# Node transposes of a graph-network kernel: TensorE transposes replaced by two crossbar DMA transposes

## The diff under test

The TensorE transposes of n, the two ScalarE copies and the two VectorE subtractions that read them from PSUM are gone. In step 4 ScalarE writes the high f16 part of `yb` to a new tile `nhl`, with the features in two halves; in step 5 VectorE writes the low part beside it. The sync engine's queue then issues one crossbar DMA transpose for each part, from `nhl` to `hth` and `htl`. The scratch output `junk` of the score products becomes a view of `nhl`, so VectorE waits for both transposes at the start of a window. GpSimd's residual waits for the low part instead of for `yb`.

```diff
--- before.py
+++ after.py
@@ -149,7 +149,8 @@
         x1 = [sb(f"x1_{i}", [GB, D]) for i in range(SLOTS)]
         mask0 = [sb(f"mask0_{i}", [GB, P], BF16) for i in range(SLOTS)]
         scol = [sb(f"scol{i}", [2 * GB]) for i in range(SLOTS)]
-        junk = sb("junk", [2 * GB, D], BF16)
+        nhl = sb("nhl", [2, KD, GB, P], F16)
+        junk = nhl[:].rearrange("p i c b d -> p (i c b d)").bitcast(BF16).rearrange("p (n d) -> p n d", d=D)
 
 
         rl = sb("rl", [GB, P])
@@ -241,9 +242,10 @@
         eps_ok = sem("eps_ok")
         ln1_small = sem("ln1_small")
         n_ok = sem("n_ok")
-        nt_ps = sem("nt_ps")
-        h_hi = sem("h_hi")
-        h_lo = sem("h_lo")
+        n_hi = sem("n_hi")
+        n_lo = sem("n_lo")
+        hth_in = sem("hth_in")
+        htl_in = sem("htl_in")
         rb_ok = sem("rb_ok")
         ffn1_ps = sem("ffn1_ps")
         gelu_ok = sem("gelu_ok")
@@ -310,6 +312,14 @@
                 apart(sp)
                 sp.dma_start(adjin[:], grp(adj_dram, it, s)).then_inc(adj_in, 16)
 
+            def turn_n(it, k):
+
+                for i, (dst, ready, landed) in enumerate(((hth, n_hi, hth_in), (htl, n_lo, htl_in))):
+                    sp.wait_ge(ready, stage(it, k, 1, 1))
+                    apart(sp)
+                    sp.dma_start_transpose(dst[k % 2][:].rearrange("p c (b i) -> p (c b) i", i=P),
+                                           nhl[:, i].rearrange("p c b d -> p (c b d)")).then_inc(landed, 16)
+
             load_nodes(0, 0)
             load_edges(0, 0)
 
@@ -355,6 +365,8 @@
                     sp.wait_ge(l_out, group(it, q - 1, 2, 2))
                     apart(sp)
                     sp.dma_start(grp(out_dram, it, q - 1), ob[(q - 1) % 2][:]).then_inc(out_st[(q - 1) % 2], 16)
+                if has(it, k + 1):
+                    turn_n(it, k + 1)
                 for l in prepared(it, k):
                     if l + 1 < L:
                         piece(2 * l + 2)
@@ -414,7 +426,8 @@
             def ffn1(it, k, m):
                 l, h = layer(k), k % 2
                 if m == 0:
-                    pe.wait_ge(h_lo, stage(it, k, 2, 2))
+                    pe.wait_ge(hth_in, stage(it, k, 16, 16))
+                    pe.wait_ge(htl_in, stage(it, k, 16, 16))
                     if isinstance(it, int) and it == 0 and k % SLOTS == 0:
                         pe.wait_ge(w_ok, 2 * l + 2)
                 if m >= HB or has(it, k - 1):
@@ -501,12 +514,6 @@
                         turn_probs(e1, pt_ps)
                     if step >= 2 and has(it, k):
                         ffn2(it, k, step - 2)
-                    if step == 4 and has(it, k + 1):
-                        pe.wait_ge(n_ok, stage(it, k + 1, 1, 1))
-                        for c, ps in enumerate(psG):
-                            for b in range(GB):
-                                last = pe.transpose(ps[:, b * P:(b + 1) * P], yb[:, b, c * P:(c + 1) * P], ident[:])
-                            last.then_inc(nt_ps, 1)
 
                 for l in prepared(it, k):
                     hidden_bias(l)
@@ -599,13 +606,13 @@
                     if step == 2 and phase == 1 and has_group(it, q - 1):
                         act.wait_ge(l_low, group(it, q - 1, 2, 2))
                         act.activation(ea[:], ea[:], ACT.Exp).then_inc(l_ea, 1)
+                    if step == 4 and has(it, k + 1):
+                        act.wait_ge(n_ok, stage(it, k + 1, 1, 1))
+                        act.activation(nhl[:, 0].rearrange("p c b d -> p b c d"),
+                                       yb[:].rearrange("p b (c d) -> p b c d", d=P), ACT.Copy).then_inc(n_hi, 1)
                     if step == 4 and has(it, k - 1):
                         act.wait_ge(ln2_small, stage(it, k - 1, 4, 4))
                         norm(rr, rr, ln2, ACT.Identity).then_inc(n2_ok, 1)
-                    if step == 5 and has(it, k + 1):
-                        for c, ps in enumerate(psG):
-                            act.wait_ge(nt_ps, stage(it, k + 1, 2, c + 1))
-                            act.activation(hth[(k + 1) % 2][:, c, :], ps[:], ACT.Copy).then_inc(h_hi, 1)
                     if step in (3, 5) and phase == 0 and has_group(it, q - 1):
                         half = int(step == 5)
                         act.wait_ge(l_low, group(it, q - 1, 2, half + 1))
@@ -718,6 +725,9 @@
             def window(it, k):
                 q, phase = l1_of(k)
                 l1 = has_group(it, q)
+                if has(it, k):
+                    dve.wait_ge(hth_in, stage(it, k, 16, 16))
+                    dve.wait_ge(htl_in, stage(it, k, 16, 16))
                 for step in range(MF):
                     if step == 0 and has(it, k + 2):
                         score_half(it, k + 2, 0, q - (phase <= 1))
@@ -759,6 +769,11 @@
                             last = dve.tensor_scalar(yb[:, b, :], psG[b // 2][:, b % 2 * D:(b % 2 + 1) * D],
                                                      mv1[:, b, 0:1], ln1[:, 1, b:b + 1], ALU.subtract, ALU.mult)
                         last.then_inc(n_ok, 1)
+                    if step == 5 and has(it, k + 1):
+                        dve.wait_ge(n_hi, stage(it, k + 1, 1, 1))
+                        dve.tensor_tensor(nhl[:, 1].rearrange("p c b d -> p b c d"),
+                                          yb[:].rearrange("p b (c d) -> p b c d", d=P),
+                                          nhl[:, 0].rearrange("p c b d -> p b c d"), ALU.subtract).then_inc(n_lo, 1)
                     if step == 5 and l1 and phase == 0:
                         dve.wait_ge(x_ok, stage(it, q // SLOTS * PER + 2 * SLOTS + q % SLOTS, 2, 2))
                         stats(x1[q % SLOTS], st3, 0, GB).then_inc(l_stats, 1)
@@ -795,11 +810,6 @@
                         last.then_inc(pt_ok, 1)
                     if has(it, k):
                         gelu_parts(it, k, step)
-                    if step == 5 and has(it, k + 1):
-                        for c, ps in enumerate(psG):
-                            dve.wait_ge(h_hi, stage(it, k + 1, 2, c + 1))
-                            dve.tensor_tensor(htl[(k + 1) % 2][:, c, :], ps[:], hth[(k + 1) % 2][:, c, :],
-                                              ALU.subtract).then_inc(h_lo, 1)
 
                 for l in prepared(it, k):
                     split_piece(2 * l)
@@ -885,7 +895,7 @@
                     inverse_std(mv2, ln2, ln2_small, lambda j: stage(it, k - 1, 4, j))
                 if has(it, k + 1):
                     l, h = layer(k + 1), (k + 1) % 2
-                    pool.wait_ge(n_ok, stage(it, k + 1, 1, 1))
+                    pool.wait_ge(n_lo, stage(it, k + 1, 1, 1))
                     pool.tensor_tensor(rb[h][:], yb[:], rows[:, l, 0:1, :].broadcast_to((P, GB, D)),
                                        ALU.mult).then_inc(rb_ok, 1)
                     pool.wait_ge(rb_ok, stage(it, k + 1, 2, 1))
```

## The computation

```python
h = relu(layernorm(x))
for l in range(3):                                    # first network
    s = si[:, :, None] + sj[:, None, :] + attn_b[l]   # si, sj = h @ attn_w[l] halves
    attn = softmax(where(adj + eye > 0, leaky_relu(s, 0.2), -inf))
    n = layernorm(h + attn @ h) * g1[l] + beta1[l]
    ff = gelu(n @ W1[l] + b1[l]) @ W2[l] + b2[l]      # 256 -> 1024 -> 256
    h = layernorm(n + ff) * g2[l] + beta2[l]
x = x + h
h = relu(layernorm(x))                                # second network: one attention layer
attn = softmax(where(adj == 0, -1e9, leaky_relu(f1 + f2.T, 0.2)))
out = x + elu(attn @ h)
```

## The kernel as it stood

| what | value |
|---|---|
| median time | 2689.11 us |
| profiled execution, its own time | 2688.69 us |
| span of the profiled execution | 2686.9 us |
| TensorE (matmul) busy | 2501.1 us, 93% |
| VectorE busy | 2038.7 us, 76% |
| ScalarE busy | 2036.4 us, 76% |
| GpSimd busy | 1617.0 us, 60% |
| chain that ended last | TensorE 69%, VectorE 13%, ScalarE 12%, issue 4% |
| transposes of n on TensorE (L508) | 768, 102.0 us busy, 28.2 us idle before them |
| mean granted TensorE clock | 0.972 of full |

### Its profile

The page is one execution under the profiler, slowest core; times in us unless marked ns, Lnnn a source line. Parts: engine busy times, 40 slices in busy tenths (PEclk is TensorE's granted clock), DMA queues, the critical chain, the costliest instruction groups (busy, mean ns, idle before and its releaser), DMA issues.

```text
span 2686.9 us, 52533 instructions
## 1 busy us (share of the span) xinstructions
PE 2501.1 (93%) x16775; PEld 1785.8 (66%) x16872; DVE 2038.7 (76%) x7280; ACT 2036.4 (76%) x4298; POOL 1617.0 (60%) x1613
## 2 busy tenths in 40 slices
PE   2899999999999999999999999999999999999962
PEld 2677766776667676766667666776766676777641
DVE  3777787778878787778877787877877788877753
ACT  2577778778887887778887888777887878878753
POOL 2355576556765676566665567565765667555662
PEclk8799999999999999999999999999999999999985
DMA  5100010001100020001100011000110001000000
GB/s 170 32 1 1 25 48 5 9 29 52 36 13 9 21 66 24 13 29 32 43 19 9 29 52 38 13 5 25 52 38 13 29 26 47 19 11 28 21 27 33
DMA packets 96571, 80.07 MB, mean 30 GB/s; under 512 B 8208, under 2 KB 94992, under 8 KB 96272
## 3 DMA queue, kind: packets, MB, share of 16 engines
q1 hardware_dynamic: 96272, 76.45, 9.4%
HBM read 59.66 MB, written 16.78 MB: 28 GB/s over the span
## 4 chain that ended last, share of the span: by engine, by line
PE 69%; DVE 13%; ACT 12%; issue 4%; POOL 1%; SPq 1%; DMA 0%; DVEq 0%; another core or an unknown queue 0%; POOLq 0%; ACTq 0%
PE psH L425 27%; PE psY L439 26%; PE psG L409 6%; DVE junk L656 3%; PE psG L508 2%; PE psT L403 2%; ACT psH L560 2%; PE psT L493 2%; DVE glo L672 2%; DVE st L644 2%; PE psT L396 2%; ACT e L553 2%; DVE yb L759 2%; ACT le L553 2%; ACT L560 2%
## 5 line engine op out<-in xcount | busy, mean ns | idle before, releaser
L439 PE MATMUL psY<-w2h,ghi 128*128 128x256 f16 x3072 | 838.3, 273 | 19.9 <-DVE glo L672 12.4
L560 ACT ACTIVATE ghi<-psH,b1col 128x512 f16<-128x512 f32 x768 | 533.1, 694 | 426.2 <-PE psH L425 425.0
L439 PE MATMUL psY<-w2l,ghi 128*128 128x256 f16 x3072 | 837.9, 273 | 0.0
L439 PE MATMUL psY<-w2h,glo 128*128 128x256 f16 x3072 | 837.9, 273 | 0.0
L672 DVE TENSOR_TENSOR glo<-psH,ghi 128x512 f16<-128x512 f32 x768 | 528.2, 688 | 368.5 <-ACT psH L560 368.2
L425 PE MATMUL psH<-hth,w1h 128*128 128x512 f16 x1536 | 582.8, 379 | 9.7 <-DVE glo L672 5.5
L425 PE MATMUL psH<-htl,w1h 128*128 128x512 f16 x1536 | 582.6, 379 | 0.0
L425 PE MATMUL psH<-hth,w1l 128*128 128x512 f16 x1536 | 582.6, 379 | 0.0
L560 ACT ACTIVATE psH<-psH,b1col 128x512 f32<-128x512 f32 x768 | 511.6, 666 | 0.0
L439 PEld LDWEIGHTS psY<-w2h,ghi 128*128 128x128 f16 x3072 | 300.7, 98 | 125.0 <-DVE glo L672 26.1
L439 PEld LDWEIGHTS psY<-w2l,ghi 128*128 128x128 f16 x3072 | 300.8, 98 | 102.4
(11 more groups left out here) (89 smaller groups left out, 4384.2 us busy)
## 6 DMA issues: line engine op xcount, KB each, us to landing
xin<-in_x_dram SPq DMA_DIRECT2D x32, 512.0 KB, 4.1
x<-in_x_dram SPq DMA_DIRECT2D x32, 512.0 KB, 5.3
out_dram<-ob SPq DMA_DIRECT2D x32, 512.0 KB, 3.2
adjin<-in_adj_dram SPq DMA_DIRECT2D x32, 256.0 KB, 4.3
adj<-in_adj_dram SPq DMA_DIRECT2D x32, 256.0 KB, 2.9
glo<-in_L_gnn_W_dram SPq DMA_DIRECT2D x3, 1024.0 KB, 5.0
ghi<-in_L_gnn_W_dram SPq DMA_DIRECT2D x3, 1024.0 KB, 5.5
rows<-in_L_gnn_g_dram SPq DMA_DIRECT2D x2, 384.0 KB, 5.1
```

The lines of the kernel that those rows point to most:

```text
L439: last = pe.matmul(psY[b // 2][:, b % 2 * D:(b % 2 + 1) * D], g[:, c, b * P:(b + 1) * P], w[:, l, c, :], start=(c == 0 and n == 0 and b % ...
L560: last = act.activation(dst, psH[hid(k, m)][:], ACT.Gelu, bias=b1col[:, layer(k), m:m + 1], scale=1.0 / WSCALE)
```

## A guess before measuring

TensorE, 93% busy, was taken to set the pace. A net loss of about 1.7 us in 96 stages made 163 us; part absorbed left about 90 us, so 2780 us, range 2620 to 3060.

## Timing with the edit

New time over old: 1.1213, so slower.

The changed kernel takes 3014.41 us (median; 3013.79 to 3015.36) against 2688.56 us: 326 us more, a ratio of 1.1213 (95% interval 1.1193 to 1.1232).

The account below looks back on a forecast made before the run.

Parts of the forecast that it names:

- the sum: Over 96 stages: a net loss of about 1.7 us each is 163 us; part absorbed leaves about 90 us, so 2780 us.
- the landing of the transposes: At a window's start: two in series from 1408.5 end at 1417.1, against a possible start at 1414.3; TensorE waits some 2.8 us.
- TensorE's saving: TensorE's transposes of n go: 2% of the chain, about 54 us, up to 130 us with waits; 1.1 us in the window.
- the residual's delay: GpSimd's residual starts near 1409.7 instead of 1406.03; VectorE starts some 3 us late in 64 stages, overlapping the landing's delay.
- the two reasons given for it: Added latency on two loops: transposes landing late for TensorE at the window's start, and GpSimd's late residual delaying VectorE's score products.
- The high part takes 1.10 us, the low part 1.2 us: ScalarE's high part costs what its two copies cost now, 1.10 us; VectorE's low part about 1.2 us; work about the same.
- almost no room: GpSimd's residual work ends at about 1415.56 and VectorE's eight score products start about then, so almost no slack.
- Part is absorbed in VectorE's waits for ScalarE: Of the 163 us loss, part is taken up in VectorE's waits for ScalarE, which leaves about 90 us.
- Only the 64 stages that feed another layer pay on this loop: GpSimd's loop: VectorE would start some 3 us late in the 64 stages whose result feeds another layer.
- The way to the other side: Transposes land in 2 to 3 us each, residual's delay absorbed: about 2600 us; faster by over 0.2% given 0.25.

## Review

### Why the prediction was right in direction and wrong in size

The main cause of the 326 us is one wait. In the changed kernel GpSimd's residual waits for the low half-precision part of n (the first norm's result, `yb`) instead of for n itself. That puts ScalarE's high part and VectorE's low part into a loop that goes from n over GpSimd's four passes to VectorE's score products at the start of the next window, and from them to the next n. With that wait alone put back, the kernel took 2736.5 us instead of 3014.4, so 278 of the 326 us, 85%, come from it; with the residual of the old kernel held back by 3.4 us, against 4.9 in the changed one, and without any DMA transpose, that kernel took 2836.9 us instead of 2688.6.

The step that failed is the sum. It priced a stage by the landing of the transposes, 1.7 us net of TensorE's saving, and let part of that be absorbed, which left 90 us; the residual's delay, though named, was not in it. The runs show 3.38 us in each of 96 stages, by the residual's delay, and a landing that limits next to nothing. So the forecast of a slower kernel came out in part by luck: one of the two reasons given for it held, and the sum went by the other.

Point by point:

- **The high part takes 1.10 us, the low part 1.2 us.** Right: 1.07 and 1.23 us.
- **The transposes land in series, 4.3 us each, so TensorE waits 2.8 us at each window's start.** Wrong. They landed in 3.2 and 3.1 us and overlapped, as the second was issued 1.4 us behind the first. In 94 of the 96 windows the second landed at least 0.3 us before TensorE's matmuls came to it, by 1.3 us in the median. With both issued 2.4 to 2.5 us later, TensorE started within 0.3 us of the landing in 94 windows, and the kernel still took 3018 us.
- **The residual starts 3.7 us later, and VectorE's score products have almost no room behind it.** The right mechanism, mis-sized: the start moved by 4.9 us on the mean (from 0.33 to 5.19 us after n). ScalarE begins the high part 2.77 us after n on the mean, with a table load and gelus still ahead of it when n is ready; the estimate put this at 1.45 us, from one window. "Almost no room" holds for two thirds of the 64 windows whose products read GpSimd's result (in the kernel before, that pass ended 0.2 to 0.7 us ahead of the first product); in the other third it ended 2.1 to 2.2 us ahead. The 0.34 us that was read for these products is the second network's product; theirs follow each other at the same distance, so nothing hangs on it.
- **TensorE's saving counts against the loss: 2.8 us less 1.1 us, in 96 stages, makes 163 us.** Wrong. In the changed kernel the loop over GpSimd and VectorE sets the pace and TensorE's share of the chain is 12%. With the transposes issued later TensorE waited 66.6 us at the windows' starts, and the time grew by 4 us; a saving on it buys as little.
- **Part is absorbed in VectorE's waits for ScalarE, which leaves 90 us.** Wrong, and the step that nearly halved an estimate already too small. Those waits did not shrink (383 us against 368): idle time that moves along with the round takes up nothing of a delay. What did take some up was the room ahead of the products and 0.6 us between the products and the next n; of the residual's 4.9 us, 3.38 us were paid in each of 96 stages. Of a delay of 3.4 us in the old kernel, 1.55 us were paid.
- **Only the 64 stages that feed another layer pay on this loop.** Incomplete. In the other 32 windows the score products don't wait, but they start while GpSimd's late passes run, and in 24 of them one or two of the first products are held, most for 2.2 to 2.6 us instead of 0.4. These stages grew no less than the rest, by 3.7 us against 3.3. The Trainium skill, "SBUF — State Buffer", section "SBUF: two separate sides", says that VectorE operations with two inputs in SBUF and GpSimd operations that read SBUF take turns on a shared pair of ports, each holding it for a whole instruction. The trace agrees: every product that lasted over 1 us ended 0.3 us after the GpSimd pass beside it, and the low part, which has two such inputs, took 2.37 us when the residual's passes ran beside it and 1.25 us when GpSimd's second pass was kept away from it.

The way to the other side that was named, transposes landing in 2 to 3 us each and the residual's delay absorbed, almost came true for the landing. It brought no gain, as most of the residual's delay was not absorbed.

Even with the residual early, the change is no gain: 2736.5 us is 1.8% above the time before. TensorE's matmul time is down from 2501 to 2448 us there, and more than that is lost again. The trace shows three costs that can account for it: the low part held by GpSimd's passes (2.37 us), GpSimd waiting for ScalarE's norm behind the high part (75.5 us in all, 25.3 before), and TensorE waiting at the first matmuls (30.7 us). From this kernel, holding GpSimd's second pass until the low part is done gave 2756 us, and issuing the transposes later gave 2806 us. So GpSimd's chain and the landings are both near the limit; their shares stay open, and the high part ahead of the norm was not tried by itself.

### What to carry to other kernels

Before a producer's signal is swapped for a later one, follow what the consumer feeds until it comes back to the producer's engine: if that loop has little room (here 0.2 us in the window that was looked at, up to 2.2 in others), most of the delay is paid in each round (3.4 of 4.9 us), however idle the engines in the loop are. Work taken off the busiest engine counts as long as that engine still sets the pace; subtract it from a loss only if both lie on the same loop. When the order of engines is shifted, ask as well which operations with two SBUF inputs now run beside GpSimd's passes.

### What the runs showed of the hardware

A crossbar transpose of 256 KB from SBUF to SBUF occupies the sync engine's queue for 1.25 us in the median and lands 3.1 to 3.2 us after its issue, about as long as the plain loads of the same size from HBM in the same run (3.0 and 3.9 us). The two transposes of each stage move in 202,752 packets over 192 transposes, 1,056 each; the count of packets under 512 B rose by the same 202,752.

VectorE's product with two f32 inputs in SBUF, 0.42 us by itself, took up to 2.61 us beside a GpSimd pass of 2.35 us. In the kernel with the residual on n the GpSimd pass behind a held low part was slowed too, from 2.35 to 2.75 us on the mean.
